# Last layer's drain: middle results in spare PSUM columns, zeroing by a bitwise and

**Profiler page.** The page is one execution under the profiler, slowest core; times in us unless marked ns, Lnnn a source line. Parts: engine busy times, 40 slices in busy tenths (PEclk is TensorE's granted clock), DMA queues, the critical chain, the costliest instruction groups (busy, mean ns, idle before and its releaser), DMA issues. The chain is left out here.

```text
span 3591.3 us, 39225 instructions
## 1 busy us (share of the span) xinstructions
PE 2347.4 (65%) x11273; PEld 1796.7 (50%) x11274; DVE 2323.1 (65%) x5431; ACT 1312.5 (37%) x3317; POOL 2571.6 (72%) x2563
## 2 busy tenths in 40 slices
PE   1894003666656898892666997995766663567776
PEld 0221002444435776672665665664555553566776
DVE  4997854777766666657994443337888873245666
ACT  0001222333322232321222332333333325689997
POOL 5777777777776777762887777777777767777770
PEclk9997555555557778875666998995555555677777
DMA  5102543444432222221223549544443436122221
GB/s 109 26 14 52 161 114 95 128 131 133 133 106 53 63 63 67 60 62 34 82 80 98 155 147 116 158 137 121 116 117 112 116 89 178 34 54 63 68 71 54
DMA packets 276744, 338.37 MB, mean 94 GB/s; under 512 B 66162, under 2 KB 162165, under 8 KB 276509
## 3 DMA queue, kind: packets, MB, share of 16 engines
q1 hardware_dynamic: 200946, 296.09, 26.7%
q0 software_dynamic: 75584, 39.74, 8.9%
HBM read 185.99 MB, written 150.00 MB: 94 GB/s over the span
## 5 line engine op out<-in xcount | busy, mean ns | idle before, releaser
L2327 PE MATMUL banks<-l_terms,l_hot 128*128 x2350 | 398.7, 349 | 205.9 <-POOLq L2271 111.1
L419 POOL DMA_INDIRECT dest_ring<-x,dst_index x392 | 408.6, 1042 | 155.7 <-issue 118.8
L2275 POOL DMA_INDIRECT l_terms<-table,table_index x392 | 420.2, 1072 | 136.6 <-issue 112.4
L2327 PEld LDWEIGHTS banks<-l_terms,l_hot 128*128 128x128 f32 x2350 | 386.8, 262 | 218.5 <-issue 218.5
L419 POOL DMA_INDIRECT l1a_ring<-table,table_index x392 | 398.0, 1015 | 135.0 <-issue 119.2
L419 POOL DMA_INDIRECT l2b_ring<-table2b,table_index x392 | 386.2, 985 | 126.4 <-issue 119.3
L419 POOL DMA_INDIRECT l_ring<-table,src_index x392 | 381.0, 972 | 126.1 <-issue 119.1
L419 POOL DMA_INDIRECT l2a_ring<-table,table_index x392 | 373.3, 952 | 122.5 <-issue 118.2
L2294 ACT ACTIVATE l_squares<-l_count,l_targets 128x128 bf16<-128x128 f16 x1175 | 358.9, 388 | 8.3 <-DVEq L2346 3.5
L1183 PE MATMUL banks<-ident,l_n_rows 128*128 128x128 f32 x196 | 53.1, 426 | 261.4 <-ACT l_n_rows L1151 261.4
L2360 DVE TENSOR_REDUCE l_t<-banks 128x256 f32<-128x512 f32 x98 | 67.1, 685 | 234.1 <-PE banks L2327 230.0
(11 more groups left out here) (401 smaller groups left out, 6456.3 us busy)
## 6 DMA issues: line engine op xcount, KB each, us to landing
table<-dest_table SPq DMA_DIRECT2D x49, 264.0 KB, 3.4
l_n_h<-table SPq DMA_DIRECT2D x49, 264.0 KB, 3.1
dest_xin<-x SPq DMA_DIRECT2D x49, 256.0 KB, 3.0
l_n_x<-x SPq DMA_DIRECT2D x49, 256.0 KB, 4.1
nodes_after<-l_n_x SPq DMA_DIRECT2D x49, 256.0 KB
table<-l_n_out SPq DMA_DIRECT2D x49, 256.0 KB, 2.8
l1a_attr<-edge_attr SPq DMA_DIRECT2D x49, 256.0 KB, 3.2
edge_gaps<-l1a_gap SPq DMA_DIRECT2D x49, 256.0 KB
```

The source lines that it names most:

```text
L419: pool.indirect_dma_start(out=ring[:, slot, q, :], out_offset=None, in_=table, in_offset=bass.IndirectOffsetOnAxis(ap=index[:, n * Q + q:n ...
L2275: pool.indirect_dma_start(out=term(c, 0)[:, q * F:(q + 1) * F], out_offset=None, in_=k.t3, in_offset=bass.IndirectOffsetOnAxis(ap=k.table_ ...
L2327: last = pe.matmul(k.banks[:, bass.ds(out[n], PARTS * F)].rearrange("p (t f) -> p t f", t=PARTS), hot[:, b % HOTS, n, :], data, start=Fals ...
```

**Starting point.**

- median of 3 runs: 3591.28 us (3581.59 to 3591.63)
- profiled execution, its own time: 3593.12 us
- its span in the profile: 3591.3 us
- busy: TensorE, VectorE, ScalarE, GpSimd: 65%, 65%, 37%, 72%
- gathers of the last layer (GpSimd, 392): 420.2 us busy, mean 1072 ns
- squares and relus of the last layer (ScalarE): 358.9 and 166.6 us busy
- drain: reduction, zeroing by memset (98 each): mean 685 and 698 ns

**Reference program.**

```python
    def _L3_gnn_ref(feature, src, dst, W, bias):
        ...
        src_all = jnp.concatenate([src, loops])
        dst_all = jnp.concatenate([dst, loops])
        deg = jax.ops.segment_sum(jnp.ones_like(dst_all, dtype=feature.dtype), dst_all, num_segments=n)
        deg = jnp.maximum(deg, 1.0)[:, None]
        inv_sqrt_deg = jax.lax.rsqrt(deg)
        h = jnp.einsum('ni,oi->no', feature * inv_sqrt_deg, W)
        agg = jax.ops.segment_sum(h[src_all], dst_all, num_segments=n)
        out = jax.nn.relu(agg * inv_sqrt_deg + bias)
        return out
    ...
    h = jnp.maximum(_layernorm(x, axis=-1), 0.0)
    x = x + _L3_gnn_ref(h, src, dst, L3_gnn_W, L3_gnn_bias)
```

**Patch.** The spare columns 96 to 127 of each node's PSUM place (`own`) take the drain's results, except that of the bias, which still goes to the SBUF tile `now`. The choice by mask comes ahead of the zeroing, with a wait for its end, and the zeroing is an integer `bitwise_and` of the 96 columns with a tile of zeros in SBUF (`nothing`, made once at the layer's start) in place of the memset. `chosen` is signalled ahead of `drained`.

```diff
@@ -2252,6 +2252,7 @@
         node_steps = sb("node_steps", [UNITS, UNIT], I32)
         one = sb("one", [P, 1])
         zeros = sb("zeros", [P, LINE], BF16)
+        nothing = sb("nothing", [P, PARTS * F])
         node_isd = sb("node_isd", [P, k.JN])
         squares = sb("squares", [P, STEP, P], BF16)
         hot = sb("hot", [P, HOTS, STEP, P])
@@ -2334,6 +2335,7 @@
                 order = k.dve
                 order.enter(dve)
                 order.note(dve.memset(zeros[:], 0.0))
+                order.note(dve.memset(nothing[:], 0.0))
                 order.note(dve.memset(one[:], 1.0))
                 order.settle(dve.memset(terms[:, NC * WIDTH:], 0.0))
                 dve.sem_inc(k.prepared.sem, 1)
@@ -2354,17 +2356,21 @@
                     place, c, half = u % (WINDOW // UNIT), u // 2, u % 2
                     sums = k.banks[:, place * UNIT * P:(place + 1) * UNIT * P].rearrange("p (n w) -> p n w", w=P)
                     nodes = slice(u * UNIT, (u + 1) * UNIT)
-                    now = t[:, u % RING, :, :]
+                    now, own = t[:, u % RING, :, :], sums[:, :, PARTS * F:]
                     done = dve.value_load(node_steps[u:u + 1, UNIT - 1:UNIT], min_val=1, max_val=k.BLOCKS)
                     dve.wait_ge(k.merged.sem, done)
-                    order.settle(dve.tensor_reduce(now, sums[:, :, 0:2 * F].rearrange("p n (t f) -> p n f t", t=2), AX, ALU.add))
-                    order.settle(dve.tensor_tensor(now, now, spread(node_isd[:, nodes], UNIT, F), ALU.mult))
-                    order.settle(dve.tensor_tensor(now, now, k.b3[:].unsqueeze(1).to_broadcast([P, UNIT, F]), ALU.add))
-                    order.settle(dve.scalar_tensor_tensor(now, now, 0.0, sums[:, :, 2 * F:3 * F], ALU.max, ALU.add))
-                    dve.memset(sums[:, :, 0:PARTS * F], 0.0).then_inc(k.drained.sem, 1)
+                    order.settle(dve.tensor_reduce(own, sums[:, :, 0:2 * F].rearrange("p n (t f) -> p n f t", t=2), AX, ALU.add))
+                    order.settle(dve.tensor_tensor(own, own, spread(node_isd[:, nodes], UNIT, F), ALU.mult))
+                    order.settle(dve.tensor_tensor(now, own, k.b3[:].unsqueeze(1).to_broadcast([P, UNIT, F]), ALU.add))
+                    order.settle(dve.scalar_tensor_tensor(own, now, 0.0, sums[:, :, 2 * F:3 * F], ALU.max, ALU.add))
                     dve.wait_ge(*k.base_loaded[c % BASES].at(c // BASES + 1))
-                    dve.copy_predicated(base[:, c % BASES, half * UNIT:(half + 1) * UNIT, :], spread(k.has_edges[:, nodes], UNIT, F), now
-                                        ).then_inc(k.chosen.sem, 1)
+                    order.note(dve.copy_predicated(base[:, c % BASES, half * UNIT:(half + 1) * UNIT, :],
+                                                   spread(k.has_edges[:, nodes], UNIT, F), own))
+                    dve.wait_ge(order.sem, order.base + order.k)
+                    dve.sem_inc(k.chosen.sem, 1)
+                    bits = sums[:, :, 0:PARTS * F].bitcast(I32)
+                    dve.tensor_tensor(bits, bits, nothing[:].bitcast(I32).unsqueeze(1).to_broadcast([P, UNIT, PARTS * F]), ALU.bitwise_and
+                                      ).then_inc(k.drained.sem, 1)
                 order.close()
 
             @block.sync
```

**Effect.** Change in run time: -0.52%.

The kernel with the change takes 3569.64 us (median of 4 runs, 3567.35 to 3574.72), beside 3591.26 us for the kernel before (median of 4, 3581.59 to 3591.63): a ratio of 0.9948, with a 95% interval of 0.9928 to 0.9968. The profiled execution took 3574.72 us, its span is 3572.9 us.

The account below looks back on a forecast made before the run. Gathers bound the last layer up to about 3255 us, then ScalarE; freer gathers save some 9 us, 6 to 7 us after masking, against up to 3 us, partly hidden, for later zeroing: 3585 us, range 3573 to 3594.

Parts of the forecast that it names:

- the sum for the gathers: Last layer, 3000 to 3250 us: 193 gathers at 0.95 + 0.30 us would take 241 us instead of 250, some 9 us saved.
- the masking of state rows: These operations keep two SBUF inputs after the change, so the some 9 us from freer gathers was cut to 6 to 7 us.
- every operation with two SBUF inputs: VectorE's drain: three of a unit's six operations read two SBUF tensors and were taken to contend with GpSimd's gathers.
- That gathers, not the drain's own length, decide the stretch: Last layer: GpSimd's gathers set the pace up to about 3255 us, then ScalarE; VectorE's drain is rarely awaited, 15.3 us in all.
- the price of a free gather: GpSimd in the last layer: an undisturbed gather takes 0.95 us with 0.30 us before it.
- That ScalarE could follow: 3000 to 3250 us: ScalarE's idle time, 12 of the last 100 us and 50 of the first, lets it follow faster gathers.
- The later zeroing: Drain: zeroing 0.95 instead of 0.70 us, unit free some 0.6 us later; up to 3 us on five waits, partly hidden.

**Why the prediction was wrong: the direction was right, the gain was sized at 6 us and was 15 to 22.**

The step that failed is the sum for the gathers: it put what they lose at 9 us, took 2 to 3 us off for the masking of state rows, and blamed every operation with two SBUF inputs. In the trace of before they lose 13.8 us over the same stretch and 17.2 us up to the point where they stop setting the pace, the masking is behind 1 us in all, and nearly all of the loss comes from one pair of operations.

The main cause of the faster time: before, VectorE's choice by mask, which read two SBUF tensors, stood directly behind the memset that zeroed a unit's sums, and a gather that GpSimd started from that memset's start on was let go only 0.89 us after it. The change takes away both halves of that pair: the memset becomes a bitwise and, and the choice gets its data from PSUM and comes first. The mean gather fell from 1072 to 946 ns, TensorE waited 92.0 instead of 111.1 us for gathers, ScalarE, which waits for TensorE to use up its one-hot matrices, 66.2 instead of 79.7 us, and the layer took 14.6 us less. What shows it most narrowly is the kernel before with nothing but a wait between memset and choice: gathers of 959 ns and 0.9967 of the time (0.9953 to 0.9980).

Point by point:

- That gathers, not the drain's own length, decide the stretch up to some 3260 us, and ScalarE the rest: right. The chain left the gathers at 3269 us before and at 3187 us after; ScalarE was full from 3200 instead of from some 3275 us.
- That the drain lengthens the gathers: right, and so was the price of a free gather, 0.95 + 0.30 us: 200 gathers started in the 250 us after 3000 us, 1.25 us for each. But I put it on all operations with two SBUF inputs, and by themselves they cost little. With the memset alone replaced by the bitwise and, those operations stay as they were, and 392 gathers lose 5.6 us instead of 49.8 us to the drain and the masking. The Trainium skill, page SBUF — State Buffer, section Who interferes with whom, says that a VectorE instruction with two SBUF inputs contends with a GpSimd instruction that reads SBUF; the runs agree on the condition (with the choice's data in PSUM the hold is gone) but show that its size hangs on what stands ahead: at most 0.25 us alone, up to 0.92 us behind the memset.
- The sum of 9 us: this term was too small. It took the gathers of 3000 to 3250 us as 193, by adding the counts of the windows; windows that share an edge both count the gather that lies across it. By their starts there are 189. They took 13.8 us above 0.945 us each, and up to the chain's leaving the gathers at 3269 us the excess is 17.2 us. That ScalarE could follow was right, though its idle time in the last 100 us of that stretch was 13.7 us by the rows, not 12.
- The deduction for the masking of the state rows, 2 to 3 us: wrong. Those products have two SBUF inputs, but no memset directly ahead: the gathers beside them are late by 1.0 us in all before, and 0.8 us after.
- The later zeroing: its size was right (0.97 us instead of 0.70 us, and its end 0.66 us later behind the drain's last sum, for 0.6 us forecast), and TensorE waits 19.0 instead of 15.3 us for it. What that took off the gain no run isolates; the layer's 14.6 us are net of it.
- The range reached down to 3573 us and the median is 3569.64 us. 14.6 us of the 18.4 us between the two profiled spans were made in the last layer, the other 3.8 us ahead of it, where profiles of the same work differ by up to 16.7 us (first gather at 2944.9 to 2961.6 us). A gain of 14.6 us alone, 3577 us, would have lain inside the range, but it is over twice the 6 us that were forecast. That the median fell below 3573 us thus hangs on time that the change did not touch as well; the kernel before itself, at 3591.26 us here, had medians of 3581.72 and 3584.77 us in the two other sessions.

Each half of the change is enough to free the gathers, as it takes away one half of the pair: with the bitwise and alone the mean gather was 959 ns and the kernel took 0.9965 of before (0.9953 to 0.9977), and with the memset put back into the kernel after, behind the choice, 946 ns and 0.9964 (0.9950 to 0.9977). The second half adds at most 13 ns per gather to the first.

**What to carry to other kernels.**

Where GpSimd issues gathers that set the pace, list what VectorE runs directly behind each memset: in these runs, whose memsets were all of PSUM columns, an operation with two SBUF inputs there cost the gathers most of the memset's length as well as its own reading. A wait between the two, another order, or one input in PSUM freed them. Here a wait, two changed lines, took the time to 0.9967 of before, beside 0.9948 for the rewritten drain, and the intervals of the two overlap. And line up the slow instances of one engine with the starts of the other's operations before naming the culprit: in this trace all 77 gathers that started around a memset ended at one distance behind it, which the mean durations by window hid.

**What the runs showed of the hardware that was not expected.**

- A memset of PSUM columns by VectorE holds no gather by itself: 0.94 to 0.95 us for each of the 40 gathers that started in one with the choice ahead of it, and of the 61 in the first of two memsets. The page SBUF — State Buffer of the Trainium skill, section Who interferes with whom, says that an instruction with at most one SBUF input, outside the two-port modes, does not contend with GpSimd; the trace agrees.
- A hold can begin before the row of the operation that causes it: gathers were held from the memset's start, 0.60 us ahead of the choice's row, and let go 0.89 us after it, although the choice's own row lasts 0.44 us. With two memsets in a row, six gathers were held that had begun up to 0.12 us before the second one's row.
- The memset's row understates it. It lasts 0.70 us for 768 elements, but it starts 0.23 us after the end of the sum for which it waits, where the other operations of the drain start 0.03 us after theirs, and a choice that waits for its end starts 0.15 us after it. The and over the same elements has a row of 0.97 us and starts 0.03 us after that sum; the choice behind it, with no wait, starts 0.91 us after the sum's end, behind the memset 0.84 us. So the and costs 0.07 us more, not the 0.27 us between the rows.
